# A ViT tower's second attention: score tiles in pairs, projections from two-part operands, values evicted by ScalarE

**Trace summary.** How to read it: one execution, slowest core, us unless ns; L and a number is a source line. 1 busy time by engine, 2 the same in 40 slices (tenths; PEclk the granted TensorE clock), 3 DMA queues, 4 the chain that set the end, 5 groups by cost and what they waited for, 6 DMA issues and landing times.

```text
span 423.0 us, 8759 instructions
## 1 busy us (share of the span) xinstructions
PE 396.7 (94%) x3478; PEld 341.8 (81%) x3484; DVE 282.0 (67%) x582; ACT 189.1 (45%) x446; POOL 80.2 (19%) x54
## 2 busy tenths in 40 slices
PE   8999998999999789999999999998999969899996
PEld 5768887888888458888989999998895657689993
DVE  0396267847887977769985997798855795650112
ACT  1486576536677437761424355243213324312123
POOL 0244044516564512410000002000000230020000
PEclk9989899999999999999999999999999997999999
DMA  8826110100111010694442456364000000006812
GB/s 287 315 88 208 59 50 1 51 2 26 52 37 40 1 50 3 185 279 142 119 127 67 105 168 186 108 211 150 0 2 0 3 5 2 2 0 169 279 51 101
DMA packets 15400, 39.43 MB, mean 93 GB/s; under 512 B 2616, under 2 KB 3768, under 8 KB 15232
## 3 DMA queue, kind: packets, MB, share of 16 engines
q1 hardware_dynamic: 13776, 37.51, 28.5%
q10 hardware_dynamic: 1584, 1.36, 1.0%
HBM read 37.66 MB, written 1.20 MB: 92 GB/s over the span
## 4 chain that ended last, share of the span: by engine, by line
PE 72%; DVE 14%; ACT 5%; issue 3%; SPq 2%; DMA 2%; POOL 1%; DVEq 0%; ACTq 0%
PE ring L716 10%; PE ring L717 8%; PE ring L718 8%; PE acc L716 5%; PE acc L717 5%; PE acc L718 5%; PE ring L1207 4%; PE ring L1218 4%; PE ring L706 3%; SPq L590 2%; PE ring L845 2%; PE ring L693 2%; PE ring L774 2%; ACT region_x L1390 2%; PE acc L1110 2%
## 5 line engine op out<-in xcount | busy, mean ns | idle before, releaser
L716 PE MATMUL ring<-hn_hi,w_hi 128*128 128x304 f32 x256 | 82.3, 322 | 2.1 <-POOL w_lo L2134 1.5
L717 PE MATMUL ring<-hn_lo,w_hi 128*128 128x304 f32 x256 | 77.6, 303 | 0.0
L718 PE MATMUL ring<-hn_hi,w_lo 128*128 128x304 f32 x256 | 77.2, 302 | 0.0
L716 PEld LDWEIGHTS ring<-hn_hi,w_hi 128*128 128x128 f32 x256 | 48.3, 189 | 7.2 <-POOL w_lo L2134 1.9
L716 PE MATMUL acc<-act_hl,w_hi 128*128 128x304 f32 x160 | 49.5, 309 | 4.2 <-POOL act_hl L2163 2.4
L717 PEld LDWEIGHTS ring<-hn_lo,w_hi 128*128 128x128 f32 x256 | 48.4, 189 | 0.1
L718 PEld LDWEIGHTS ring<-hn_hi,w_lo 128*128 128x128 f32 x256 | 48.4, 189 | 0.0
L717 PE MATMUL acc<-act_hl,w_hi 128*128 128x304 f32 x160 | 48.3, 302 | 0.0
L718 PE MATMUL acc<-act_hl,w_lo 128*128 128x304 f32 x160 | 48.1, 301 | 0.0
L2134 POOL TENSOR_TENSOR w_lo<-raw,w_hi 128x1024 fp32r<-128x1024 f32 (+1 forms) x16 | 36.6, 2296 | 54.6 <-ACT w_hi L1317 54.6
L1901 DVE TENSOR_TENSOR act_hl<-region_x 128x1216 fp32r<-128x1216 f32 x32 | 44.8, 1420 | 0.3
(11 more groups left out here) (266 smaller groups left out, 775.8 us busy)
## 6 DMA issues: line engine op xcount, KB each, us to landing
raw<-in_pieces SPq DMA_DIRECT2D x26, 512.0 KB, 4.0
region_x<-onehot_rows SPq DMA_DIRECT2D x56, 152.0 KB, 3.9
region_x<-in_mlp SPq DMA_DIRECT2D x9, 512.0 KB, 4.7
raw<-in_mlp SPq DMA_DIRECT2D x7, 512.0 KB, 3.9
region_x<-in_patches SPq DMA_DIRECT2D x6, 288.0 KB, 5.7
csb<-in_csb SPq DMA_DIRECT2D x1, 1514.0 KB, 13.2
raw<-in_pieces SPq DMA_DIRECT2D x4, 256.0 KB, 2.9
out<-region_x SPq DMA_DIRECT2D x4, 256.0 KB, 2.0
```

Of the source, the lines that this page charges most:

```text
L716: mm(out, w[0][cols_w], x[0][cols_x], start=start, stop=False)
L717: mm(out, w[0][cols_w], x[1][cols_x], start=False, stop=False)
L718: return mm(out, w[1][cols_w], x[0][cols_x], start=False, stop=stop)
```

**Old kernel.**

- time, median of 3 runs: 424.47 us (423.83 to 425.93)
- profiled execution, its own time: 425.09 us
- its span in the profile: 423.0 us
- PE busy: 396.7 us (94%)
- PEld (weight loads) busy: 341.8 us
- DVE (VectorE) busy: 282.0 us (67%)
- ACT (ScalarE) busy: 189.1 us (45%)
- POOL (GpSimd) busy: 80.2 us (19%)
- chain that ended last: PE 72%, DVE 14%, ACT 5%

**Computes.**

```python
h = tokens(x)                                        # 16 images x 38 tokens (608), 256 features
h = h + attn0(layernorm(h)); h = h + ffn0(layernorm(h))
h = h + attn1(layernorm(h)); h = h + ffn1(layernorm(h))

def dora(x, m, V, A, Bm, b):
    Vu = V + Bm @ A
    return x @ (m / (norm(Vu) + 1e-8) * Vu).T + b
# attn1: 16 heads of 16 features; it attends over the 16 images, once for each token position
q = dora(query, mag_q, dir_q, A_q, B_q, bias_q); v = dora(query, mag_v, dir_v, A_v, B_v, bias_v)
k = query @ k_w.T + k_b
attn = softmax(einsum('nqd,nkd->nqk', q, k) * 16 ** -0.5)
out = einsum('nqk,nkd->nqd', attn, v) @ out_w.T + out_b
```

**Patch.** The second attention's three weights are split into fp32r parts (ScalarE, then VectorE), and its normalised input too, in the two runs; q, k and v are then made of three fp32r matmuls for each fp32 one. The score tiles of the first chunk go to the four acc banks, and VectorE and ScalarE treat two tiles in neighbouring banks with one instruction; GpSimd still scales single tiles. The five value tiles become three, two in a bank, and ScalarE evicts them instead of VectorE; their bias is added after the weighting, which is the same sum since the weights add up to one. Fourteen matmuls without use (`FILL2`) stand ahead of the second chunk's weighted values, and 18 instead of 15 after the third norm. In every norm, the second half's mean and mean square each come of one matmul on a sum of the two chunks, which VectorE and GpSimd form, and ScalarE squares the second mean ahead of the first logarithm.

```diff
@@ PE @@
+                    if hf:
+                        pe.wait_ge(half_summed, n + 1)
+                        last = mm(p[:, 0:HT], mean_set[:, :], hc[:, 1, 0, :], start=True, stop=True)
...
+                    if hf:
+                        pe.wait_ge(squares_summed, n + 1)
+                        last = mm(p[:, 0:HT], mean_set[:, :], sq[:, 1, 0, :], start=True, stop=True)
...
-            keep_busy(15)
-
-
-            pe.wait_ge(normed, 6)
-            pe.wait_ge(dora_done, 1)
-            pe.wait_ge(loaded["k2"], 16)
+            keep_busy(18)
+
+
+            pe.wait_ge(second_lo_done, 3)
+
             def project2nd(mc, run):
                 t0, n = RUN2[run]
-                tok = hn[:, :, t0:t0 + n]
-                project(("q2", mc, run), dora_w[0][:, :, mc * 128:(mc + 1) * 128], tok)
-                project(("k2", mc, run), wk2[:, :, mc * 128:(mc + 1) * 128], tok)
+                tiles = [(open_tile("q2", mc, run)[:, 0:n], wq2_hl), (open_tile("k2", mc, run)[:, 0:n], wk2_hl)]
+                out = slice(mc * 128, (mc + 1) * 128)
+                pe.wait_ge(hn_hi_done, 4 + run + 1)
+                for p, (w_high, w_low) in tiles:
+                    for kc in range(KC):
+                        mm(p, w_high[:, kc, out], hn_hi[:, kc, t0:t0 + n], start=(kc == 0), stop=False)
+                        mm(p, w_low[:, kc, out], hn_hi[:, kc, t0:t0 + n], start=False, stop=False)
+                pe.wait_ge(hn_lo_done, 4 + run + 1)
+                for p, (w_high, _) in tiles:
+                    for kc in range(KC):
+                        last = mm(p, w_high[:, kc, out], hn_lo[:, kc, t0:t0 + n], start=False, stop=(kc == KC - 1))
+                    last.then_inc(tiles_filled, 1)
...
+            def values2(g):
+                pe.wait_ge(dve_evac, evacuated("score2", 0, 1 if g < 2 else 3))
+                p = open_tile("v2", g)
+                for i, (t0, r) in enumerate(SG[2 * g:2 * g + 2]):
+                    for kc in range(KC):
+                        last = three(p[0:r, D * i:D * i + D], hn2, wv2_hl, (slice(None), kc, slice(t0, t0 + r)),
+                                     (slice(None), kc, slice(0, D)), kc == 0, kc == KC - 1)
+                last.then_inc(tiles_filled, 1)
+
             project2nd(0, 0)
             project2nd(0, 1)
             project2nd(1, 0)
             scores2(0, 0)
+            scores2(0, 2)
             project2nd(1, 1)
-            scores2(0, 2)
...
+            values2(0)
+            values2(1)
             scores2(1, 0)
-            pe.wait_ge(dve_evac, evacuated("v2", 4))
-            weighted2(four, 0, 0)
-            weighted2(four, 0, 1)
+            values2(2)
             scores2(1, 2)
-            weighted2(four, 0, 2)
-            weighted2(four, 0, 3).then_inc(pv2_filled, 1)
+            pe.wait_ge(act_evac, evacuated("v2", 2))
+            for j in range(4):
+                last = weighted2(four, 0, j)
+            last.then_inc(pv2_filled, 1)
             p = [open_tile("pv2", qd) for qd in range(4)]
+            for _ in range(FILL2):
+                mm(p[0][:, 320:512], constb("ident"), constb("select")[:, 0:192], start=True, stop=True)
@@ ScalarE @@
                 squares(1)
+                square_mean(1)
                 log(0)
-                square_mean(1)
...
+            for w, high in zip((dora_w[0], wk2, dora_w[1]), (wq2_hl[0], wk2_hl[0], wv2_hl[0])):
+                A(high, w, ACT.Copy).then_inc(second_hi_done, 1)
             norm(2)
+            act.wait_ge(normed, 6)
+            for t0, n in RUN2:
+                A(hn_hi[:, :, t0:t0 + n], hn[:, :, t0:t0 + n], ACT.Copy).then_inc(hn_hi_done, 1)
...
+            exponentials2(0)
+            keys2(1, 1)
+            exponentials2(2)
+            act.wait_ge(dora_done, 1)
+            values2(0)
+            values2(1)
+            values2(2)
+            exponentials2(4)
+            exponentials2(6)
@@ VectorE @@
+                V.tensor_tensor(hc[:, 1, 0, :], h[:, 0, HT:T], h[:, 1, HT:T], ALU.add).then_inc(half_summed, 1)
...
+                V.tensor_tensor(low, w, high.bitcast(F32), ALU.subtract).then_inc(second_lo_done, 1)
...
+                V.tensor_tensor(hn_lo[:, :, t0:t0 + n], hn[:, :, t0:t0 + n], hn_hi[:, :, t0:t0 + n].bitcast(F32),
+                                ALU.subtract).then_inc(hn_lo_done, 1)
...
+                settle(V.tensor_reduce(nm.rearrange("p (i x) -> p i x", i=2), p4, AXX, ALU.max, negate=True))
+                V.tensor_tensor(prob2_all[:, 320 * i:320 * i + 640].rearrange("p (i x j) -> p i x j", i=2, j=32), p4,
+                                nm.rearrange("p (i x) -> p i x", i=2).unsqueeze(3).to_broadcast([128, 2, 10, 32]),
+                                ALU.add).then_inc(dve_evac, 2)
...
             queries2(0, 0)
             queries2(0, 1)
             queries2(1, 0)
             shift2(0)
-            shift2(1)
+            shift2(2)
+            queries2(1, 1)
             sums2(0)
...
+            sums2(2)
             turn2(0)
...
+            shift2(4)
+            turn2(2)
+            shift2(6)
+            sums2(4)
+            sums2(6)
+            turn2(4)
+            turn2(6, 1)
+            turn2(7, 1)
@@ GpSimd @@
+            def sum_squares(n):
+                pool.wait_ge(squared, 2 * n + 2)
+                G.tensor_tensor(sq[:, 1, 0, :], sq[:, 1, 0, :], sq[:, 1, 1, :], ALU.add).then_inc(squares_summed, 1)
```

More of the change, by code:

```diff
@@ L60 @@
 VEC = dict(b_lin=(0, 2), cls=(2, 2), class_tok=(4, 2), bias_q=(6, 2), k_b=(8, 2), out_b=(10, 2),
-           gn_w=(12, 8), gn_b=(20, 8), mag_q=(28, 1), mag_v=(29, 1), even=(30, 1), odd=(31, 1))
-NVEC = 32
+           gn_w=(12, 8), gn_b=(20, 8), mag_q=(28, 1), mag_v=(29, 1), even=(30, 1), odd=(31, 1),
+           bias_v=(32, 2))
+NVEC = 34
 FOLD = 64 + S + 3
@@ L179, in psum_order @@
     project2nd(1, 0)
-    for j in range(2):
+    for j in range(4):
         add("dve", "score2", 0, j)
     project2nd(1, 1)
+    for g in range(2):
+        add("act", "v2", g)
+    for j in range(2):
+        add("dve", "score2", 1, j)
+    add("act", "v2", 2)
     for j in range(2, 4):
[L184 to L187, removed]
         add("dve", "score2", 1, j)
@@ L214 @@
 IN_ACC = {("score1", 0, i): i for i in range(4)}
+IN_ACC.update({("score2", 0, j): j for j in range(4)})
+IN_ACC.update({("v2", g): g for g in range(3)})
 RING_TILES = [t for t in PSUM_TILES if t[0] not in IN_ACC]
@@ L259 @@
 FILL = (5, 4, 5)
+FILL2 = 14
 SPLITS0 = {0: (), 1: (5,), 2: (), 3: (6,), 4: (7,), 5: (8,), 6: (9, 10), 7: (11,), 8: (), 9: ()}
@@ L289, in build @@
         vec = sb("vec", [128, NVEC])
-        rows = sb("rows", [128, 16 + 256])
+        rows = sb("rows", [128, 16])
         tokadd = sb("tokadd", [128, KC, S])
@@ L398, in build @@
         v2 = cut(5 * D, "p (g n) -> p g n", g=5)
-        prob2 = [cut(320) for _ in range(8)]
-        prob2t = [cut(320) for _ in range(8)]
+        prob2_all, prob2t_all = (cut(8 * 320) for _ in range(2))
+        prob2, prob2t = ([a[:, 320 * i:320 * i + 320] for i in range(8)] for a in (prob2_all, prob2t_all))
         negmax2, rden2 = cut(80), cut(80)
@@ L432, in build, with banks @@
         onehot_hbm = nc.dram_tensor("onehot_rows", (64, T), F32, kind="Internal").ap()
-        ring = [ctx.enter_context(nc.psum_tensor(f"ring{i}", [128, 512], F32)) for i in range(RING)]
-        acc = [[ctx.enter_context(nc.psum_tensor(f"acc{i}{hf}", [128, 512], F32)) for hf in range(2)]
-               for i in range(KC)]
+        second = [(half[:, 0, 0:512], half[:, 0, 512:1024], half[:, 1, 0:512]) for half in (w_hi, w_lo)]
+        second = [[w.rearrange("p (k n) -> p k n", k=KC) for w in three_of] for three_of in second]
+        wq2_hl, wk2_hl, wv2_hl = zip(*second)
+        def banks(name, n):
+            whole = ctx.enter_context(nc.psum_tensor(name, [128, 512 * n], F32))
+            return whole, [whole[:, 512 * i:512 * i + 512] for i in range(n)]
+        ring_all, ring = banks("ring", RING)
+        acc_all, acc = banks("acc", 4)
+        acc = [acc[0:2], acc[2:4]]
         four = [acc[i][hf] for i in range(KC) for hf in range(2)]
@@ L461, in build @@
         mean_squared = sem("mean_squared")
+        half_summed = sem("half_summed")
+        squares_summed = sem("squares_summed")
         var_done = sem("var_done")
@@ L504, in build @@
         prob2_scaled = sem("prob2_scaled")
+        second_hi_done = sem("second_hi_done")
+        second_lo_done = sem("second_lo_done")
         o2_even_done = sem("o2_even_done")
@@ L677, in norm @@
                     p = open_tile("mean", n, hf)
-                    for kc in range(KC):
-                        last = mm(p[:, 0:HT], mean_set[:, :], h[:, kc, hf * HT:(hf + 1) * HT],
-                                  start=(kc == 0), stop=(kc == KC - 1))
+                    if hf:
+                        pe.wait_ge(half_summed, n + 1)
+                        last = mm(p[:, 0:HT], mean_set[:, :], hc[:, 1, 0, :], start=True, stop=True)
+                    else:
```

(88 more changed lines are left out.)

33 lines of the change are left out of this document (removed).

**Outcome.** Faster: a run takes 1.2% less time than it did.

| | before | after |
|---|---|---|
| median | 423.83 us (421.89 to 425.93, 5 runs) | 418.44 us (416.06 to 420.29, 5 runs) |
| ratio | | 0.9883, 95% interval 0.984 to 0.9925 |
| profiled execution, its span | 425.09, 423.0 us | 416.32, 414.5 us |
| DVE busy, ACT busy, POOL busy | 282.0, 189.1, 80.2 us | 284.7, 194.5, 83.7 us |

The change makes the kernel about 5.0 us faster by the ratio (1.17% of 423.83; 3.2 to 6.8 us by the interval); the two medians lie 5.4 us apart. The two profiled executions lie further apart, 8.5 us in span: 425.09 us lies near the top of the range of before, 416.32 near the bottom of that of after.

What follows compares the result with a forecast made beforehand. VectorE bounds the second attention from 334 to 348 us, then TensorE at clock 0.63 to 357. Net 5.6 us there, 1.2 for the clock and 2.0 for norms make 8.8, to 415.7, rounded to 416.0; range 411.5 to 420.5 us.

Steps and rivals of the forecast that it cites:

- The rival that the forecast named: Second attention: pairs lengthen the chain through ScalarE and GpSimd, TensorE idles, its clock falls; 428 us; chance of slower 0.05.
- Pairs of tiles: Second attention, VectorE: some 19 instructions go, each worth up to 0.2 us; with overlap of neighbours counted as 2.5 us.
- Value evictions off VectorE: Second attention: VectorE loses the five value evictions, 2.0 us.
- Projections: Second attention's q and k on TensorE: 48 fp32r matmuls replace 32 fp32, 1.9 us less; waiting for the high part costs 0.8.
- The clock: Output projection after the second attention: shorter stage and filler make a kept clock a little better than even, 1.2 us.
- the better case: Output projection: the clock is kept, so its 16 instructions take 4.3 us instead of 6.5, returning 2.2.
- The norms: Four norms: the second half's wait ahead of centring goes, about 0.7 us idle; with matmuls saved, 2.0 us.
- If GpSimd's sum is in time: Condition on the norms' 2.0 us: the second half's wait goes in each of four norms only if this holds.

**Why the forecast's direction and range were right, and its largest term wrong.**

The forecast was 416.0 us, with a range of 411.5 to 420.5, from terms of 8.8 us; measured were 418.44 us and a gain of 5.0 (3.2 to 6.8). The main cause of the gain, by the rows of the two profiled executions, is that three parts of the second attention and its norms grew shorter: by 3.0 us the stretch from the first maximum to the last transposition, in which VectorE is busy nearly throughout (19.14 to 16.14 us); by 2.0 us the output projection, whose clock no longer fell (6.38 to 4.38 us); and by 1.7 us the four norms together. Of the first, 0.8 us came back with the evictions on VectorE again and 0.9 with fp32 projections; the tiles in pairs, which were the largest term of the forecast, have no part in it that can be measured.

In the times, taking back the parts one by one cost 2.5 us for the filler, 2.2 for the projections from parts, 1.9 for the norms and 0.8 for the eviction by ScalarE, 7.4 in all, and single tiles instead of pairs gained 1.1; that makes 6.3, against 5.0 measured. A difference of two such ratios is uncertain by over 2 us, so that only the first two are barely clear of noise; the rows carry the sizes, and the times only agree with them. That the two profiled executions lie 8.5 us apart, as far as 416.0 lies from the 424.47 of before, is chance: they stand near the top and the bottom of their ranges. And that 418.44 us lies in the range is owed to a range 9 us wide, with the pairs' 2.5 us missing.

The rival that the forecast named, pairs that lengthen the chain until TensorE idles and its clock falls already for values and scores, did not come: VectorE did wait 0.81 us for GpSimd, but the clock was 1.00 from the first maximum to the last transposition.

**Pairs of tiles, forecast 2.5 us: wrong, 0.** The step took each of 19 saved instructions at 0.13 us, with 0.2 as the most, by the durations of instructions of 256 and 608 elements. It failed twice. First, the saving is smaller, since instructions on VectorE overlap: a subtraction of 320 elements lasts 0.49 us in the records, but its successor starts after 0.41; one of 640 lasts 0.82, and its successor starts after 0.74. Two of 320 cost 0.82 us from start to start, one of 640 costs 0.74: 0.08 saved. In all, VectorE's busy time fell by 1.08 us, 0.06 for each instruction. Second, VectorE's idle time grew by 1.26 us: 0.81 of it are waits for GpSimd that single tiles don't have, since a pair is handed on only when both its tiles are done, and GpSimd still scales them one by one; the rest is in short gaps between the pair instructions. With single tiles the stretch took 15.96 us, with pairs 16.14. The Trainium skill says on its page "VectorE: DVE Perf Modes" (section "The TRN2 errata — SBUF-src ops pay a fixed extra latency per instruction") that with operands in SBUF a single large tile pays a fixed cost once and many small ones pay it each. In busy time this case agrees, with 1.08 us for 19 instructions, of which 11 read SBUF; the time it returned is nil.

**Value evictions off VectorE, forecast 2.0 us: the mechanism was right, and 0.8 us of the size is shown.** The five of before were busy for 2.0 us. But part of that went with their form: three instructions without a bias, put back on VectorE, added only 1.17 us to its busy time, and the stretch grew by 0.78. What the change of form brought wasn't tried by itself.

**Projections, forecast 1.9 us less 0.8: right in size, with one part left out.** (48 matmuls at 0.14 us are 6.7 us and not the 6.8 of the forecast, which changes little.) Ahead of the first scores they took 5.18 us from parts instead of 6.35, and the wait for the high part cost 0.87 more than before; that leaves 0.3. The fourth projection, behind the first scores, took 1.69 us instead of 2.04 with fp32 operands. What the forecast left out is the value projections, 2.85 us instead of 3.45 for those ahead of the second chunk's scores; with both in fp32, VectorE stood still for 0.9 us until the second chunk's scores came. Together 1.64 us by rows, of which the longer filler after the norm makes up half a microsecond, so that about 1.1 are left. That this is the forecast's net figure is in part luck, since the value projections were not in it.

**The clock, forecast 1.2 us of a possible 2.2: right, and the better case came in the profiled execution.** Before, TensorE stood still for 2.3 us ahead of the second chunk's weighted values, and the granted clock fell to 0.50 (the 1.2 GHz level) from 347.8 to about 354.6 us. With the filler it stayed at 1.00 (2.4 GHz); without it, after 3.3 idle us, it was 0.53 and 0.61 and the output projection took 7.0 us. The Trainium skill's page "TensorE: Matmul & The Clock Gate" (section "What's actually happening") says that the array's clock is passed whole or halved by how busy it has been of late; these three traces agree. The filler is no guarantee: in two variants that have it, one with the values evicted by VectorE and one with the norms of before, the clock was at 0.50 for 3.4 and 3.3 us over the last weighted values, which took 3.1 and 3.3 us instead of 2.5; TensorE had stood still for 1.4 us just ahead of them in the one, and for 2.0 us ahead of the filler in the other. With single tiles and with fp32 projections it also stood still for 1.4 us or more in this place, and the clock stayed at 1.00; what decides between them was not found. Fillers put into the kernel before, on the heels of the first chunk's weighted values, kept the clock too and shortened the output projection by 2.1 us in their profiled execution, yet the time fell by no more than its uncertainty (ratio 0.9944 to 1.0026).

**The norms, forecast 2.0 us: right in three of four, 1.7 by rows.** The forecast read a wait of 0.7 us in each norm; four of these are 2.8 us, and why only 2.0 were counted wasn't said. The second to fourth norm gained 0.72, 0.66 and 0.66 us, since VectorE no longer waits for the second squared mean. The first lost 0.35: GpSimd was inside a weight split of 2.66 us when the squares were there, and its sum began 1.1 us late. "If GpSimd's sum is in time" was the condition, and in the first norm it is met in some executions only: over the five traces with the changed norms this norm took 5.94 to 7.24 us, 6.64 on average, against 6.66 before. In three of them it was VectorE's own sum that was late, as it ran beside the split and took 1.75 to 2.62 us instead of 0.47, which the forecast did not count.

A residue stays open. The stretch from the first maximum to the last transposition is 3.0 us shorter. Of that, 0.78 and 0.86 are shown by putting the eviction and the fp32 projections back. Against before, VectorE's busy time there fell by 2.2 us even with single tiles (17.61 to 15.41), and the five evictions of before account for 1.9 of that from their starts to those of their successors (336.66 to 337.79 and 338.82 to 339.55 us). Its idle time fell by about 1.0 (1.53 to 0.55); how much of that comes from the banks and order of the first chunk's tiles wasn't tried.

**What to carry to other kernels.**

Price merged instructions by start-to-start distances, not by durations, and then ask who waits for the merged unit: a pair is as late as its second half, so the next engine must be paired as well or the saving comes back as a wait. Before counting a gain on a busy engine, look at the granted clock behind its idle stretches; fourteen matmuls without use kept the output projection at 4.4 us instead of 7.0 in the profiled executions, and at 4.5 and 4.8 in two in which the clock fell even so. A condition such as "if the helper engine is in time" is to be checked for each place where the code runs, and so is what else the helper engine does at that moment.

**What the runs showed of the hardware.**

The granted clock falls in short stretches of about 4 us in every profiled execution, in places that differ between the kernels, also where their code is the same: at 26 to 31 and 44 to 48 us in that of before, at 41 to 46 in that of after, at 26 to 31, 142 to 147 and 361 to 365 with single tiles. The mean clock of five executions of the kernel after was 0.977, 0.977, 0.987, 0.995 and 0.995, and their times were 420.3, 420.1, 418.4, 416.1 and 416.3 us. The two with the highest clock are the quickest, and the profiled one is among them; where the clock fell in the others isn't recorded. That spread of 4 us is nearly as large as the gain, so the effects of 1 to 2 us were read from rows.

TensorE also stood still, with no wait that the profile shows, among the last weighted values: for 1.10 us with single tiles (343.0 to 344.1 us, at a clock of 1.00), 1.71 us with fp32 projections and 1.23 us without the filler, but 0.1 in the kernel after, which had such a stop of 1.21 us among the filler's matmuls instead (338.7 to 339.9 us). These times are in the kernels' totals; their cause was not found.

VectorE and GpSimd held each other up where they ran side by side in the first norm. VectorE's sum of two operands of 128 x 304 took 0.47 us alone, and 2.62, 2.06 and 1.75 us where it started after GpSimd's weight split had begun (with single tiles, fp32 projections and values evicted by VectorE); it ended 0.33 us after the split each time. Where it started 0.03 us ahead of the split, in the kernel after, it took 0.47 us and the split 2.66 instead of 2.36.
